# A shared expert's down units spread over two stages, a signal for each unit, and a search that sums in float16

### What does this kernel compute?

```python
b, l, d = hidden_states.shape            # 16384 tokens, d = 192
x = hidden_states.reshape(n, d)
scores = jax.nn.sigmoid(x @ gate_weight.T)            # 16 experts
topk_score, topk_ids = jax.lax.top_k(scores.T, capacity)   # capacity 2048
xg = x[topk_ids]
gate = jax.nn.silu(jnp.einsum('ecd,efd->ecf', xg, Wg))     # 768 wide
up = jnp.einsum('ecd,efd->ecf', xg, Wu)
out = jnp.einsum('ecf,edf->ecd', gate * up, Wd)
...
shared = jax.nn.silu(hidden_states @ Ws_g.T) * (hidden_states @ Ws_u.T) @ Ws_d.T   # 384 wide
return y + shared
```

### What does the change do?

A pair's first unit signals the end of its own gate and up matmuls, where one signal stood for both units. In the shared expert, where a stage has two down units and the next has one, the second of the two is split: its first two token tiles stay and its last two go to the next stage, ahead of the unit there. The counts of the search and the matrix that sums them are float16 (the matrix is copied once more from the same accumulator), and the sum is still kept in float32.

```diff
                 first, second = [pe.matmul(self.gu_ps[v][:, half, j, :], w[v][j][rows, 3, cols], chunks[v][rows, 1, tokens],
                                            start=False, stop=True, skip_group_check=True)
                                  for half, (rows, tokens) in enumerate(halves)]
-        first.then_inc(self.pair_mm, 1)
-        second.then_inc(self.pair_mm, 1)
+            first.then_inc(self.pair_mm, 1)
+            second.then_inc(self.pair_mm, 1)
...
-    def down(self, pe, u, wd):
+    def down(self, pe, u, wd, tiles=range(TILES)):
...
-        for t in range(TILES):
+        for t in tiles:
...
-        last.then_inc(self.down_mm, 1)
+        if tiles[-1] == TILES - 1:
+            last.then_inc(self.down_mm, 1)
...
     def gated(self, act, u):
-        act.wait_ge(self.pair_mm, 2 * (u // 2 + 1))
+        act.wait_ge(self.pair_mm, 2 * u + 2)
...
     def hidden(self, dve, u):
-        dve.wait_ge(self.pair_mm, 2 * (u // 2 + 1))
+        dve.wait_ge(self.pair_mm, 2 * u + 2)
...
+    ALL, FIRST, SECOND = range(TILES), range(TILES // 2), range(TILES // 2, TILES)
+    shares = [[(u, ALL) for u in ready] for ready in downs]
+    for now, then in zip(shares, shares[1:]):
+        if len(now) == 2 and len(then) == 1:
+            held = now.pop()[0]
+            now.append((held, FIRST))
+            then.insert(0, (held, SECOND))
...
-        count = m.sb("count", [P, 2], F32)
+        count, same16 = m.sb("count", [P, 2], F16), m.sb("same16", [P, P], F16)
...
             dve.wait_ge(same_mm, 1)
+            nc.vector.tensor_copy(same16[:], small[:, 0:P])
             nc.vector.tensor_copy(same[:], small[:, 0:P]).then_inc(same_done, 1)
...
-                        last = pe.matmul(small[:, 0:1], same[:], count[:, half:half + 1], start=half == 0, stop=half == 1)
+                        last = pe.matmul(small[:, 0:1], same16[:], count[:, half:half + 1], start=half == 0, stop=half == 1)
...
-                for u in downs[p]:
-                    ff.down(pe, u, w["sd"])
+                for u, tiles in shares[p]:
+                    ff.down(pe, u, w["sd"], tiles)
```

More of the change, by code:

```diff
@@ L987, in keep_chunks @@
             act.wait_ge(self.turned, b.times(2, half + 1))
-            need(act, self.pair_mm, b.times(self.nf, -self.nf))
+            need(act, self.pair_mm, b.times(2 * self.nf, -2 * self.nf))
             self.nc.scalar.copy(self.chunks[:, b.slot(2), :, half * HALF_BLOCK:(half + 1) * HALF_BLOCK],
```

### What does the profiler show before the change?

One profiled execution on the slowest core, in us unless ns is written; L12 is line 12 of the kernel. 1 busy time (PEld: TensorE's weight loads), 2 busy tenths in 40 slices (PEclk: granted clock), 3 DMA queues, 4 the chain that ended last, 5 costly groups with the idle time before them and its releaser, 6 DMA issues. The chain is left out here.

```text
span 2703.4 us, 70466 instructions
## 1 busy us (share of the span) xinstructions
PE 2454.0 (91%) x28184; PEld 2013.1 (74%) x28184; DVE 1964.5 (73%) x4255; ACT 1519.3 (56%) x1979; POOL 1422.1 (53%) x1604
## 2 busy tenths in 40 slices
PE   4999599999999868999947999999999999999997
PEld 4777266666666557888836888888888888888886
DVE  7998799999999745777745666566666666666653
ACT  5877599999999913333323444444444444444443
POOL 6886157777777750111103555555555555555553
PEclk9999599999999979999968999999999999999998
DMA  5776567766776345233223343324343433343322
GB/s 156 222 216 197 123 148 163 162 168 163 162 168 162 110 153 157 81 86 86 80 82 88 76 83 76 81 46 82 77 81 77 82 77 64 63 79 80 46 49 24
DMA packets 244199, 295.62 MB, mean 109 GB/s; under 512 B 44320, under 2 KB 216736, under 8 KB 243872
## 3 DMA queue, kind: packets, MB, share of 16 engines
q1 hardware_dynamic: 188576, 221.86, 30.7%
q0 software_dynamic: 55296, 69.25, 15.1%
HBM read 185.61 MB, written 105.38 MB: 108 GB/s over the span
## 5 line engine op out<-in xcount | busy, mean ns | idle before, releaser
L958 PE MATMUL experts_gu_ps<-experts_chunks,experts_wgu 128*128 128x256 f16 x6144 | 704.8, 273 | 2.5 <-DVE experts_h L1010 1.5
L958 PEld LDWEIGHTS experts_gu_ps<-experts_chunks,experts_wgu 128*128 128x128 f16 x6144 | 600.0, 98 | 73.0 <-DVE experts_h L1010 1.8
L1593 POOL DMA_INDIRECT out<-experts_y,experts_ids x256 | 417.1, 1629 | 446.3 <-DVE experts_y L1693 387.8
L996 ACT ACTIVATE experts_silu<-experts_gu_ps 128x512 f32<-128x512 f32 x384 | 208.6, 595 | 628.9 <-PE experts_gu_ps L963 628.9
L1010 DVE SCALAR_TENSOR_TENSOR experts_h<-experts_gu_ps,experts_silu 128x512 f32<-128x512 f32 x384 | 251.1, 686 | 390.0 <-PE experts_gu_ps L963 304.3
L979 PE MATMUL experts_y_ps<-experts_wd,experts_h_hi 128*128 128x192 f16 x3072 | 396.3, 246 | 0.8 <-DVE experts_h_lo L1017 0.8
L800 DVE TENSOR_SCALAR att_dist<-att_d_ps 128x512 f32<-128x512 f32 x576 | 377.1, 680 | 22.8 <-PE att_d_ps L695 11.7
L979 PE MATMUL experts_y_ps<-experts_wd,experts_h_lo 128*128 128x192 f16 x1536 | 377.9, 246 | 0.0
L1580 POOL DMA_INDIRECT experts_rows<-packs,experts_ids x256 | 273.4, 1068 | 149.9 <-issue 59.4
L1017 DVE TENSOR_TENSOR experts_h_lo<-experts_h,experts_h_hi 128x512 f16<-128x512 f32 x384 | 265.6, 692 | 69.9 <-ACT experts_h_hi L1003 39.9
L979 PEld LDWEIGHTS experts_y_ps<-experts_wd,experts_h_hi 128*128 128x128 f16 x3072 | 270.5, 98 | 13.3 <-issue 10.6
(11 more groups left out here) (215 smaller groups left out, 4721.7 us busy)
## 6 DMA issues: line engine op xcount, KB each, us to landing
att_moving<-stack SPq DMA_DIRECT2D x128, 192.0 KB
att_fixed<-stack SPq DMA_DIRECT2D x256, 96.0 KB
packs<-att_xpack SPq DMA_DIRECT2D x64, 224.0 KB, 3.0
gates_pack<-packs SPq DMA_DIRECT2D x32, 448.0 KB, 4.7
values<-emb_vals SPq DMA_DIRECT2D x64, 204.0 KB
att_vals<-values SPq DMA_DIRECT2D x64, 204.0 KB
h<-emb_h SPq DMA_DIRECT2D x64, 192.0 KB
stack<-emb_q_parts SPq DMA_DIRECT2D x64, 192.0 KB
```

The source lines that it names most:

```text
L958: pe.matmul(self.gu_ps[v][:, half, j, :], w[v][j][:, s, cols], chunks[v][:, x, tokens], start=j == 0 and c == 0, stop=False, skip_group_ch ...
L996: self.nc.scalar.activation(self.silu[:, u % 2], self.gu_ps[u % 2][:, :, 0, :], ACT.Silu, scale=1.0 / SPLIT).then_inc(self.silu_done, 1)
L1593: nc.gpsimd.indirect_dma_start(out=out_dram, in_=y[:, a, s, :], in_offset=None, compute_op=ALU.add, out_offset=bass.IndirectOffsetOnAxis(a ...
```

### How fast was the old version?

| | before |
|---|---|
| median of 3 runs | 2710.37 us (2704.72 to 2713.51) |
| the profiled execution | 2705.08 us, span 2703.4 us |
| TensorE busy | 2454.0 us (91%) |
| VectorE busy | 1964.5 us (73%) |
| ScalarE busy | 1519.3 us (56%) |
| TensorE busy in a stretch of the shared expert, 1120 to 1160 us | 39.19 of 40 us |
| VectorE busy in the same stretch | 30.76 of 40 us |
| TensorE busy in a stretch of the experts, 1500 to 1700 us | 200.00 of 200 us |
| sums of counts (line 1308) | 120 matmuls, 250 ns median |

### What did the forecast say?

The prediction took TensorE's stream to set the pace: 7.8 us from the wait plus 8.4 from the sums minus 0.3 for the copy gave 16 us saved, so 2694 us, range 2686 to 2703.

### What happened to the run time?

The edit saved 0.88% of the run time.

| | before | after |
|---|---|---|
| median | 2710.72 us (2704.72 to 2713.51, 4 runs) | 2685.47 us (2682.84 to 2690.44, 4 runs) |
| ratio | | 0.9912, 95% interval 0.9889 to 0.9935 |
| profiled execution's span | 2703.4 us | 2685.8 us |
| shared expert, first gate and up matmul to last down matmul | 1051.3 to 1373.3: 322.0 us | 1056.6 to 1357.6: 301.0 us |
| three stages of it | 19.72 us | 18.47 us |

The kernel became faster by 0.88%, 23.9 us by the ratio; the interval reaches from 18 to 30 us. The row of three stages is the distance that most of them show in the profiled execution.

A forecast was written before the change was run, and what follows sets the result against it.

The forecast's parts named there:

- What bounds the shared expert: Shared expert: TensorE sets the pace, idling 8.0 us before 1536 matmuls; whatever shortens its stream shortens the kernel.
- The wait after the stage with one down unit: Shared expert: next gate and up matmuls wait for h, losing about 0.49 us, 16 times: 7.8 us, which should vanish.
- the subtraction: Shared expert: last down matmul at 1129.43, next matmul at 1130.08, down spacing 0.08 us, taken as about 0.49 us lost.
- the split does most of the work: Shared expert: six down matmuls moved from the other stage into the gap fill it with 0.49 us of work.
- the 0.2 us by which silu starts earlier: Shared expert: silu of the first unit can start some 0.2 us earlier.
- The sums: Shared expert: float16 needs two passes, not four, 0.11 us instead of 0.39; 0.28 us saved 30 times: 8.4 us.
- The copy: One more copy on VectorE costs 0.3 us.
- The experts' stage: Experts' stage: only the 2.5 us of waits could shrink; counted as 0.
- The rival: Both stages: signal gaps of some 40 ns at 240 pairs each cost 10 us, late h 10; 2714 us, called unlikely.

### Why was the prediction right in direction and too small in size?

The main cause of the measured 23.9 us is that TensorE's stream in the shared expert became denser, by two parts of about equal size. They are measured in its even part, from its first narrow gate and up matmul to its last wide one, 307.6 us before; the few us behind it are its tail. Replacing the float32 sums of counts by float16 sums took 9.4 us out of the even part when done alone, and filling the wait for h (VectorE's product, which frees the buffers of the next gate and up matmuls), by the split down unit and the signal of each unit, took 9.4 us when done without the sums; both together took 19.2 us, and a round of three stages went from 19.72 to 18.47 us.

**What bounds the shared expert: right.** The prediction held that TensorE sets the pace and that each microsecond taken from its stream shortens the kernel. The even part shrank by what TensorE was spared, and after the change TensorE is busy 40.00 of 40 us in a stretch that had 39.19.

**The wait after the stage with one down unit: right in mechanism, mis-sized.** The prediction put 0.49 us on it, 16 times, 7.8 us in all. The rows it used give more for one: the next matmul could have started at 1129.43 + 0.08 = 1129.51 and started at 1130.08, which is 0.57 us. And they give it 15 times, which is 8.6 us; the sixteenth wait is another one, 1.55 us between the first two stages, and went only to 1.33. With split and signal alone three stages lost 0.58 us, 8.7 us in 15 rounds. The even part lost 9.4 us, since 0.2 came from that first wait and 0.5 is a half unit that moved into the tail. The term that was mis-sized is the subtraction, by 0.08 us, and the count of 16 made up part of it by luck. That the split does most of the work was right (0.49 us of 0.58 by itself), and so was the 0.2 us by which silu starts earlier (the signal of each unit alone took the noted wait from 0.41 to 0.19 us). The two don't add, since the wait can be taken away only once.

**The sums: right in mechanism, mis-sized.** The prediction took the spacing of other float16 matmuls, 0.11 us for the two of a sum, and got 0.28 us for a sum, 8.4 us in all. Two matmuls with one moving column took 0.06 us from the first to the next gate and up matmul, so a sum gave 0.33 to 0.34 us. With the sums alone changed three stages lost 0.68 us, 10.2 us in 15 rounds; two waits for h that were 0.35 us longer took 0.7 of it back, which leaves the 9.4 us of the even part. The Trainium skill, "FP8 and Floating Point Precision", section "TensorE Precision Notes", counts four passes through the array for a true float32 product. The trace shows two matmuls for each float32 product and not four: 120 for 60 products before, and 60 for the 60 float16 ones. The time of a pair of products went from 0.39 to 0.06 us, more than six to one. What one such matmul does inside no run shows.

**The copy: small, as said.** The second copy of the summing matrix lengthened the idle time ahead of the first gate and up matmuls from 0.4 to 0.6 us, 0.2 against 0.3 predicted.

**The experts' stage: nearly nothing, as said.** The prediction counted 0 there. It went from 1247.8 to 1246.0 us, of which 1.4 us lie before its first narrow gate and up matmul (6.3 us before, 4.9 after). That piece goes with TensorE's clock: the granted clock in the 8 us around it was 0.64 before and 0.81 after. Behind it the stage took 1241.5 us before and 1241.1 us after. Only the signal of each unit acts there: of the six kernels of this case the three that have it took 1241.1 us, the three without it 1241.5 to 1241.6, so it is worth 0.4 us.

**The rival: gaps from more signals and a late h. The gaps didn't come, the late h twice.** The rival put 10 us on each. With the signal alone the experts' stage, which holds 384 of the 480 additional signals, was 0.5 us shorter. The Trainium skill, "TensorE: Matmul & The Clock Gate", section "The cost: per-tile semaphore tail", puts 26.3 ns for each increment on the tail behind matmuls that each increment a semaphore; if those stood in the stream here, 480 of them would be an estimate of 12.6 us by that page. The trace shows none of it, and a tail that later matmuls cover is not at odds with the page. VectorE's busy time in 40 us rose from 30.76 to 33.21 us, the same work per three stages in a shorter period, and in 13 of 15 rounds of three stages TensorE did not wait for h. In two rounds h came late and a short stage took 5.84 us instead of 5.63, 0.4 us in all and not 10. VectorE was idle ahead of that h, so the rival's mechanism, comparisons in the way, is not what made it late; the cause is open.

**The total.** 16 us were predicted and 23.9 measured. The measured median of 2685.47 us lies half a microsecond below the lower end of the range, 2686; the ratio on the 2710.4 us that the prediction started from gives 2686.5. The mis-sized terms account for 3 us of the 8: 19.2 us in the even part instead of 16. Of the rest, 1.6 us in the tail and 1.4 of 1.8 us in the experts' stage are TensorE's clock in the two profiled executions. Whether these belong to the change is open, and luck is likely in it. In the tail all four kernels with only parts of the change ran the low clock in their trace as the kernel before did, even the one with split and signal, whose last wait was also 2.09 us long. The experts' matmuls up to the first narrow one took 6.3 and 4.9 us before and after, and 6.3, 5.0, 6.2 and 6.5 in the other four. The measured interval of 18 to 30 us includes 19.2, so the timings don't ask for a further cause, nor do they rule one out.

### What carries over to other kernels?

Where one engine's stream is nearly full, look for the periodic hole and measure it from the start that could have been to the start that was; the idle time that the profile notes was 0.41 us where 0.57 were lost, since it counts from the end of a matmul of 0.25 us, while the next could have started 0.08 us after its start. Count the rounds too, and tell a wait of another kind from them. A hole behind a short piece of work is closed by moving work from the longer neighbour, as far as the neighbour keeps as much as the other engines need: here 1.48 us of down matmuls on both sides. The gate and up matmuls of a stage take 4.14 us, and a stage that waited for h took 5.70 us, so silu and h need 1.56 us from the first down matmul on, and the split alone left 0.08 us of wait. With the signal of each unit a stage that waited took 5.48 us, so they need 1.34 us, and the wait was gone. And a tiny product in float32 in the middle of a float16 stream isn't tiny: two with one column each took 0.39 us, so whole numbers small enough to be exact in 16 bits (here at most 1024) are worth counting in 16 bits.

### What was not expected of the hardware?

An operation of VectorE on one int32 column takes 0.16 us, or 1.00. The timeline of the kernel after, both engines:

```profile
1126.34 1.18 POOL L1018 TENSOR_TENSOR shared_h_lo<-shared_h,shared_h_hi 128x512 f16<-128x512 f32 x1 [6.01 <-DVE shared_h_lo L1018]
...
1126.52 1.00 DVE L1248 TENSOR_TENSOR shared_candidate<-kept_found,shared_next_int 128x1 int32<-128x1 int32 x1
...
1129.78 1.29 DVE L1011 SCALAR_TENSOR_TENSOR shared_h<-shared_gu_ps,shared_silu 128x512 f32<-128x512 f32 x2 [0.92 <-PE shared_gu_ps L963]
...
1137.64 1.16 POOL L1018 TENSOR_TENSOR shared_h_lo<-shared_h,shared_h_hi 128x512 f16<-128x512 f32 x1 [4.47 <-DVE shared_h_lo L1018]
...
1139.36 0.16 DVE L1248 TENSOR_TENSOR shared_candidate<-kept_found,shared_next_int 128x1 int32<-128x1 int32 x1
```

The long one ends at 1127.52, just when GpSimd's operation ends (1126.34 + 1.18); the short one meets no operation of GpSimd, whose last had ended at 1138.80. The Trainium skill, "SBUF — State Buffer", section "SBUF: two separate sides", describes an exclusive lock on a pair of ports that VectorE, with two inputs in SBUF, shares with GpSimd; these rows are in line with it, though no run here took GpSimd's operation away. It costs nothing here: VectorE is idle for 0.92 us ahead of the h that follows, and was for 1.77 us before the change.

A second observation is of noise: the part of the kernel ahead of the shared expert, the same in all six kernels, ended between 1050.4 and 1060.2 us in their traces, a spread of 10 us, nearly half of the whole gain. For a change of this size the period of a repeated stage told more than the span: within a trace it was the same to 0.02 us, but for the two longer rounds in each kernel with float16 sums.
